# A fused four-layer graph kernel: one attention head of four transposed by VectorE and placed by DMAs in the last layer

## Chip, cores and metric

The kernel runs on one core of one Trainium2 chip. The metric is device time in microseconds, the median of several runs. The kernel before takes 1547.32 us (three runs, 1546.93 to 1550.23).

## The reference

Four graph layers act on x of shape (8 graphs, 1024 nodes, 128 channels), each followed by a residual sum and a layer norm. Only the last one is touched here. It is an attention with four heads of 32 channels, masked by the adjacency:

```python
qkv = h @ W                                   # W: 128 x 384
q, k, v = ...                                 # (8, 4 heads, 1024, 32) each
mask = jnp.where(adj == 0, -jnp.inf, 0.0)
scores = q @ k^T / np.sqrt(32) + mask         # 1024 x 1024 for each graph and head
out = softmax(scores) @ v
x = _layernorm(x + out)
```

## The kernel before, in words

All instructions are placed by hand, one program for each engine, with semaphores between them. `layer0` to `layer2` run first and are the same before and after. `layer3` (from line 1263) is the last layer.

**Steps.** A graph has 32 steps (`STEPS`). A step is one row tile (128 nodes) and one head: step `st` belongs to pair `ib = st // 8` of row tiles, head `h = st % 8 // 2`, tile `i2 = st % 2` of the pair. So eight steps make a pair of row tiles, and steps 0 and 1 of the eight are head 0. `walk` (line 211) lets every engine run its `step` function over all steps of all eight graphs; `at(st + k)` is the step `k` ahead, `at(st - k)` the one `k` behind, also over the border of a graph. Graphs 1 to 6 run in a loop whose body holds two graphs.

**One step's work**, by the line that records it:
- TensorE `scores` (L1455, three steps ahead): two matmuls of 512 columns into PSUM `pS`, of which there are two.
- VectorE `row_min` (L1576, two steps ahead): adds the mask, writes `e_s` in SBUF (four slots) and the row's minimum. It first waits for `s_ps`, and for the transposes that last read its `e_s` slot (`et_ps1`).
- ScalarE `exponential` (L1524, one step ahead): in place in `e_s`, with the row sum.
- TensorE `turn` (L1438): eight 128x128 transposes of `e_s` into two PSUM banks `pE[0]` and `pE[1]`, four in each.
- Evacuation: ScalarE copies `pE[0]` to `et` in SBUF (L1532); `pE[1]` is copied by VectorE (L1585) in six of eight steps and by ScalarE (L1536) in the other two (`BOTH`).

**A pair's work.** `attend` (L1469) multiplies the transposed tiles of the previous pair by the values, 64 small matmuls spread over steps 0, 2, 4 and 6 of the next eight; ScalarE copies the sum (L1542), TensorE turns it back (`turn_out`, L1481), VectorE's `finish` (from line 1588) scales it by the inverse row sums in two operations (L1600) and adds the residual, `statistics` follows, GpSimd normalises, and SyncE stores 128 KB (`store`, L1358). `et` has two buffers, one for each of two pairs.

**SyncE** (SP in the profile) issues all DMAs of the steady part, strictly in order. For each graph these are 16 copies within SBUF that stack k (`stack_k`, issued at step 14, line 1324, 32 partitions by 4 KB each) and twice 16 that stack q (`stack_q`, at steps 22 and 31, line 1328, 32 partitions by 2 KB each), and four stores (line 1361). At the start of the layer SP issues 12 first copies of k, 12 of q and 16 more by `stack_q(1)` before it enters `walk`; four of k and four of q come from ScalarE's queue.

Of the kernel before, what the change touches and what calls it, by code (L numbers as in the profile page):

```python
# [20 lines left out]
ALU = mybir.AluOpType  # L21
# [1241 lines left out]
def layer3(nc, keep, out):  # L1263
# [15 lines left out]
    PREP = {10: (X, 0), 11: (X, 1), 12: (K, 0), 13: (K, 1), 20: (Q, 0), 21: (Q, 1), 22: (V, 0), 23: (V, 1)}  # L1279
    ORDER = list(PREP.values())  # L1280
    NP = len(ORDER)
    BOTH = range(1, STEPS, 4)
    ATTEND = {0: [0, 1], 2: [2, 3], 4: [4, 5], 6: [6, 7]}
    LOADS = 16 * 4 * NH
    with ExitStack() as ctx:
        m = Mem(nc, ctx, "l3")
# [4 lines left out]
        q4 = m.sb("q4", [P, NH, N], F32R)  # L1291
        v_n = [m.sb(f"v_n{k}", [P, NT, C]) for k in range(2)]
        e_s = m.sb("e_s", [P, 4, N])
        rmin = m.sb("rmin", [P, STEPS])
        rsum, rinv = m.sb("rsum", [P, PAIRS, 2, NH]), m.sb("rinv", [P, 2, 2, NH])
        et = [m.sb(f"et{k}", [P, NH, NT, PW]) for k in range(2)]
# [7 lines left out]

        START = [p_prep[:], pS[0][:, 0, :], pS[0][:, 1, :], pS[1][:, 0, :], pS[1][:, 1, :], pE[0][:], pE[1][:], p_prep[:]]
        s = {n: m.sem(n) for n in (
            "passed", "sp_passed", "x_cur", "x_ps", "x_left", "hi_done", "first0", "first1", "first2", "first3", "k_in", "q_in0", "q_in1",
            "s_ps", "l_done", "e_done", "et_ps0", "et_ps1", "et_done0", "et_done1", "v_ps", "oT_done", "o_ps",
            "rinv0", "rinv1", "scaled", "turned_left", "y_done", "out_done0", "out_done1")}

        CREDIT = {"l_done": 2, "et_ps1": 4, "et_done0": 1, "et_done1": 1, "v_ps": 2, "x_cur": 1, "oT_done": 1, "o_ps": 2, "x_left": 1,
                  "out_done0": 16, "out_done1": 16}
        block = ctx.enter_context(nc.Block())

# [29 lines left out]
        @block.sync  # L1344
        def _(sp):
            def stack_k(b, par):

                done(sp, "x_left", b * NP + ORDER.index((K, 1)) + 1)
                for g in range(4):
                    for h in range(NH):  # L1350
                        load_k(sp, par, g, h, (hi_s, lo_s)[g % 2], s["k_in"])

            def stack_q(half):
                for g in range(4):
                    for h in range(NH):
                        load_q(sp, g, h, half, s[f"q_in{half}"])

            def store(b, v):  # L1358
                norm.wait_done(sp, b * PAIRS + v)
                sp.sem_inc(s["sp_passed"], 1)  # L1360
                sp.dma_start(out[bass.ds(b, 1), v * PW:(v + 1) * PW, :].rearrange("o (t p) c -> p (o t) c", p=P), y[:, v % 2])\
                    .then_inc(s[f"out_done{v % 2}"], 16)

            def step(at, st):
                if (behind := at(st - 15)) and behind[2] % 8 == 7:
                    store(behind[0], behind[2] // 8)
                if st == 14 and (later := at(st + STEPS)):
                    stack_k(later[0], later[1])
                if st == 22 and (later := at(st + STEPS)):
                    done(sp, "x_left", later[0] * NP + ORDER.index((Q, 1)) + 1)  # L1370
                    sp.sem_inc(s["sp_passed"], 1)
# [35 lines left out]
        def _(pe):  # L1407
# [51 lines left out]
            def attend(b, par, ib, tiles):  # L1459

                if 0 in tiles:
                    done(pe, "et_done0", b * STEPS + 8 * ib + 8)
                    done(pe, "et_done1", b * STEPS + 8 * ib + 8)
# [18 lines left out]
                last.then_inc(s["o_ps"], 1)  # L1482

            def step(at, st):
                if now := at(st):
                    turn(*now)
                if st in PREP and (later := at(st + STEPS)):
                    prepare(later[0], later[1], *PREP[st])
# [13 lines left out]
        def _(act):  # L1502
# [23 lines left out]

            def evacuate(b, par, st):
                ib, h, i2 = st // 8, st % 8 // 2, st % 2
                if st % 8 == 0:
                    free(act, "v_ps", b * PAIRS + ib)  # L1530
                done(act, "et_ps0", b * STEPS + st + 1)
                nc.scalar.copy(et[ib % 2][:, h, 0:4, i2 * P:(i2 + 1) * P], pE[0][:].rearrange("p (j i) -> p j i", i=P))\  # L1532
                    .then_inc(s["et_done0"], 1)
                if st in BOTH:
                    done(act, "et_ps1", b * STEPS + st + 1)
# [8 lines left out]
            def step(at, st):  # L1544
                if ahead := at(st + 1):
                    exponential(*ahead)
                if now := at(st):
# [12 lines left out]
        def _(dve):  # L1560
# [10 lines left out]
            def row_min(b, par, st):  # L1571
                ib, i2 = st // 8, st % 2
                done(dve, "s_ps", b * STEPS + st + 1)
                free(dve, "et_ps1", b * STEPS + st)
                dve.sem_inc(s["passed"], 1)
                nc.vector.tensor_tensor_reduce(out=e_s[:, st % 4, :], in0=pS[st % 2][:].rearrange("p a b -> p (a b)"),  # L1576
                                               in1=keep.neg_a[:, 2 * ib + i2, :], scale=1.0, scalar=3e38, op0=ALU.add, op1=ALU.min,
                                               accum_out=rmin[:, st:st + 1]).then_inc(s["l_done"], 1)

            def evacuate(b, par, st):  # L1580
                ib, h, i2 = st // 8, st % 8 // 2, st % 2
                if st % 8 == 0:
                    free(dve, "v_ps", b * PAIRS + ib)
                done(dve, "et_ps1", b * STEPS + st + 1)
                nc.vector.tensor_copy(et[ib % 2][:, h, 4:8, i2 * P:(i2 + 1) * P], pE[1][:].rearrange("p (j i) -> p j i", i=P))\  # L1585
                    .then_inc(s["et_done1"], 1)

            def finish(b, par, v):
                n, slot = b * PAIRS + v, v % 2
                two = slice(2 * v, 2 * v + 2)  # L1590
                nc.vector.reciprocal(rinv[:, slot], rsum[:, v]).then_inc(s["rinv0"], 1)
                dve.wait_ge(s["rinv0"], n + 1)
                nc.vector.tensor_tensor(rinv[:, slot], rinv[:, slot], keep.has_edge[:, two, None].broadcast_to([P, 2, NH]), ALU.mult)\
                    .then_inc(s["rinv1"], 1)
                dve.wait_ge(s["rinv1"], n + 1)
# [75 lines left out]
```

## Time and profile before

| | |
|---|---|
| median of three runs | 1547.32 us |
| the profiled execution's own time | 1547.39 us |
| its span, first to last instruction | 1545.6 us |
| TensorE busy / VectorE / ScalarE / GpSimd | 1415.1 / 1052.1 / 926.6 / 267.7 us |
| last layer, from its first transposes | about 954 us to the end |

A row of groups reads: line, engine, operation, what it writes `<-` what it reads, shapes, count, then busy time in us, mean ns of one, and the idle time before it. Matmuls overlap in their pipeline, so the mean ns of one is longer than busy time over count; the rate is the latter. PEld is the load of the weights, which overlaps. `SPq ... DMA_DIRECT2D` is the time in which SyncE issues a DMA, not the transfer. In the rows on DMA queues the figures are packets, MB and the share of 16 engines' time in that stretch.

### The profile page before, as it was taken

The numbers are of one execution on the slowest core, as the hardware profiler recorded it, in microseconds if no ns is written. First come the engines' busy times: TensorE is split into PE (matmuls) and PEld (weight loads), VectorE is DVE, ScalarE is ACT, GpSimd is POOL, SyncE is SP. The second block draws the span as 40 slices with busy tenths as digits, with TensorE's granted clock in tenths as the row PEclk, the third lists the DMA queues.
The fourth block names the chain that finished last, engine by engine and source line by source line (L and its number), as shares of the span: only waits on it lengthen the run. The fifth ranks groups of instructions, "written<-read, shape, count | busy, mean of one in ns | idle before, by whom it ended". The sixth has DMA issues, their size and how long they took to land. (4 is left out here: it accounts for less than half of the span.)

```text
span 1545.6 us, 28123 instructions
## 1 busy us (share of the span) xinstructions
PE 1415.1 (92%) x9396; PEld 1106.4 (72%) x9396; DVE 1052.1 (68%) x2145; ACT 926.6 (60%) x1682; POOL 267.7 (17%) x406
## 2 busy tenths in 40 slices
PE   5999999979999999999499653899999999999997
PEld 3788888858888888888388432666666666666665
DVE  5988888933341242331477774789888898889897
ACT  3666666642141142321423766789888998889896
POOL 1244434310010010100360013011111111111112
PEclk9999999999999999999799875899999999999999
DMA  7000000000000000000000000342332223231310
GB/s 221 1 1 1 0 0 0 0 25 1 1 0 0 0 0 0 0 0 0 13 1 1 0 0 19 91 92 61 81 71 64 63 66 73 53 84 41 89 39 15
DMA packets 39940, 48.98 MB, mean 32 GB/s; under 512 B 8480, under 2 KB 26272, under 8 KB 39840
## 3 DMA queue, kind: packets, MB, share of 16 engines
q1 hardware_dynamic: 39456, 46.89, 12.4%
q8 instruction: 59, 0.97, 0.3%
q10 hardware_dynamic: 384, 0.79, 0.2%
q14 instruction: 41, 0.34, 0.1%
HBM read 9.90 MB, written 4.19 MB: 9 GB/s over the span
## 5 line engine op out<-in xcount | busy, mean ns | idle before, releaser
L1576 DVE CUSTOM_DVE_ANT_0 l_e_s<-l_pS,keep_neg_a 128x1024 f32<-128x1024 f32 x256 | 311.8, 1218 | 30.2 <-PE l_pS L1455 24.5
L1524 ACT ACTIVATE l_e_s<-l_e_s,l_rmin 128x1024 f32<-128x1024 f32 x256 | 296.5, 1158 | 16.2 <-DVE l_rmin L1576 15.7
L1438 PEld LDWEIGHTS l_pE<-keep_ident,l_e_s 128*128 128x128 f32 x2048 | 221.3, 141 | 97.5 <-issue 83.0
L1438 PE MATMUL l_pE<-keep_ident,l_e_s 128*128 128x128 f32 x2048 | 279.5, 279 | 7.8 <-issue 2.3
L679 PE MATMUL l_ps<-graph_a2t,l_n_hi 128*128 128x512 f32 x512 | 201.0, 393 | 4.8 <-DVE l_n_lo L802 4.8
L679 PE MATMUL l_ps<-graph_a2t,l_n_lo 128*128 128x512 f32 x512 | 200.2, 391 | 0.0
L1455 PE MATMUL l_pS<-l_k,l_q 128*128 128x512 f32 x512 | 192.3, 457 | 8.0 <-DMA l_q<-l_lo_s 8.0
L1532 ACT COPY l_et<-l_pE 128x512 f32<-128x512 f32 x256 | 148.8, 581 | 32.5 <-PE l_pE L1438 30.3
L1585 DVE COPY l_et<-l_pE 128x512 f32<-128x512 f32 x192 | 132.0, 688 | 16.0 <-PE l_pE L1438 15.2
L1469 PE MATMUL l_pV<-l_et,l_v_n 128*32 128x256 f32 x2048 | 136.4, 385 | 0.0
L140 POOL TENSOR_TENSOR l_ln_ve<-l_ln_mv,l_ln_consts 128x2 f32<-128x2 f32 x64 | 12.8, 200 | 675.0 <-DVE l_ln_mv L127 675.0
L423 ACT ACTIVATE l_e_s<-l_e_s,l_rmin 128x1024 f32<-128x1024 f32 x64 | 73.8, 1152 | 86.8 <-DVE l_rmin L523 86.6
L372 PE MATMUL l_pV<-l_et,l_h_n 128*128 128x256 f32 x512 | 120.9, 379 | 1.7 <-DVE l_y L537 1.7
L679 PEld LDWEIGHTS l_ps<-graph_a2t,l_n_hi 128*128 128x128 f32 x512 | 96.7, 189 | 24.7 <-issue 5.0
L809 DVE TENSOR_TENSOR l_f_lo<-l_ps,l_f_hi 128x512 fp32r<-128x512 f32 x48 | 32.6, 691 | 116.0 <-ACT l_f_hi L761 116.0
L679 PEld LDWEIGHTS l_ps<-graph_a2t,l_n_lo 128*128 128x128 f32 x512 | 96.8, 189 | 19.8
L372 PEld LDWEIGHTS l_pV<-l_et,l_h_n 128*128 128x128 f32 x512 | 96.8, 190 | 17.0 <-issue 2.1
L1469 PEld LDWEIGHTS l_pV<-l_et,l_v_n 128*32 128x32 f32 x2048 | 53.7, 109 | 61.7 <-issue 38.0
L1455 PEld LDWEIGHTS l_pS<-l_k,l_q 128*128 128x128 f32 x512 | 80.6, 193 | 22.4 <-issue 18.9
L761 ACT ACTIVATE l_f_hi<-l_ps 128x512 fp32r<-128x512 f32 x48 | 27.9, 595 | 107.0 <-PE l_ps L679 106.8
L511 DVE TENSOR_TENSOR l_t_s<-l_pS,keep_neg_a 128x1024 f32<-128x1024 f32 x64 | 78.0, 1219 | 18.0 <-PE l_pS L359 17.8
L523 DVE CUSTOM_DVE_ANT_0 l_e_s<-l_e_s,l_t_s 128x1024 f32<-128x1024 f32 x64 | 78.9, 1233 | 0.2 <-DVE l_e_s L518 0.2
(225 smaller groups left out, 2581.4 us busy)
## 6 DMA issues: line engine op xcount, KB each, us to landing
l_q<-l_hi_s SPq DMA_DIRECT2D x128, 64.0 KB, 2.0
l_q<-l_lo_s SPq DMA_DIRECT2D x124, 64.0 KB, 2.0
l_k<-l_hi_s SPq DMA_DIRECT2D x56, 128.0 KB, 2.4
l_k<-l_lo_s SPq DMA_DIRECT2D x56, 128.0 KB, 2.4
keep_x_all<-in_x SPq DMA_DIRECT2D x8, 512.0 KB, 7.0
l_a_f<-in_adj SPq DMA_DIRECT2D x8, 512.0 KB, 10.4
out_x<-l_y SPq DMA_DIRECT2D x32, 128.0 KB, 1.8
l_k<-l_k SPq DMA_DIRECT2D x12, 128.0 KB, 2.8
```

The costliest lines, as they stand in the source:

```text
L372: last = nc.tensor.matmul(pV[:, 0, :], h_n[par][:, j, :], et[ib % 2][:, j, :], start=j == 0, stop=j == NT - 1)
L423: nc.scalar.activation(e_s[:, st % 4, :], e_s[:, st % 4, :], ACT.Exp, bias=rmin[:, st:st + 1], scale=-1.0, accum_out=rsum[:, st:st + 1]).t ...
L511: nc.vector.tensor_tensor(t_s[:, st % 4, :], pS[st % 2][:].rearrange("p a b -> p (a b)"), keep.neg_a[:, st, :], ALU.mult).then_inc(s["t_do ...
L523: nc.vector.tensor_tensor_reduce(out=e_s[:, st % 4, :], in0=e_s[:, st % 4, :], in1=t_s[:, st % 4, :], scale=1.0, scalar=3e38, op0=ALU.add, ...
L679: last = nc.tensor.matmul(bank(job)[:], v[:, at:at + P], keep.a2t[:, t, n * BANK:(n + 1) * BANK], start=t == 0 and k == 0, stop=t == NT - ...
L1438: last = nc.tensor.transpose(pE[k][:, j * P:(j + 1) * P], e_s[:, st % 4, (4 * k + j) * P:(4 * k + j + 1) * P], keep.ident[:])
L1455: last = nc.tensor.matmul(pS[st % 2][:, k, :], q4[:, h, at:at + P], k4[par][:, h, k * BANK:(k + 1) * BANK], start=True, stop=True)
L1469: last = nc.tensor.matmul(pV[h * HD:(h + 1) * HD, :], v_n[par][:, j, h * HD:(h + 1) * HD], et[ib % 2][:, h, j, :], start=j == 0, stop=j == ...
L1524: nc.scalar.activation(e_s[:, st % 4, :], e_s[:, st % 4, :], ACT.Exp, bias=rmin[:, st:st + 1], scale=-1.0, accum_out=rsum[:, st // 8, st % ...
L1532: nc.scalar.copy(et[ib % 2][:, h, 0:4, i2 * P:(i2 + 1) * P], pE[0][:].rearrange("p (j i) -> p j i", i=P))\
L1576: nc.vector.tensor_tensor_reduce(out=e_s[:, st % 4, :], in0=pS[st % 2][:].rearrange("p a b -> p (a b)"), in1=keep.neg_a[:, 2 * ib + i2, :] ...
L1585: nc.vector.tensor_copy(et[ib % 2][:, h, 4:8, i2 * P:(i2 + 1) * P], pE[1][:].rearrange("p (j i) -> p j i", i=P))\
```

## The change

Steps 0 and 1 of every eight (head 0, both tiles) no longer go to TensorE. VectorE transposes each half of `e_s` (128x512) in blocks of 32x32 into a new SBUF buffer `e_t`. A block transpose leaves the 32x32 blocks where they were, so SP then issues 16 DMAs for each half (4 source partition groups by 4 target groups), each of 32 partitions by four runs of 32 floats, which put the blocks into `et`. `e_t` has one buffer for each half, so a half is written again only when all 16 DMAs of it have landed (`et_in0`, `et_in1`). The remaining six steps of eight go over TensorE as before; ScalarE copies both banks in steps 3, 5 and 7, and VectorE the second bank in steps 2, 4 and 6. `attend` runs at steps 1 (tiles 0 to 3), 4 and 6. The scaling in `finish` becomes one operation. `sp_passed`, `scaled`, `rinv0` and `rinv1` go, with their increments merged into other semaphores.

```diff
-    BOTH = range(1, STEPS, 4)
-    ATTEND = {0: [0, 1], 2: [2, 3], 4: [4, 5], 6: [6, 7]}
+    BY_VECTOR = (0, 1)
+    BOTH = (3, 5, 7)
+    TURNS = 8 - len(BY_VECTOR)
+    ATTEND = {1: range(0, 4), 4: range(4, 6), 6: range(6, 8)}
+    MOVES = 16 * 16
...
+        e_t = m.sb("e_t", [P, HALVES, BANK])
...
+        def by_tensor(st):
+            return TURNS * (st // 8) + max(0, st % 8 - len(BY_VECTOR))
+        def by_vector(st):
+            return st - by_tensor(st)
+        GT, GV = by_tensor(STEPS), by_vector(STEPS)
...
+            def move_turned(b, par, st):
+                ib, i2 = st // 8, st % 8
+                if i2 == 0:
+                    free(sp, "v_ps", b * PAIRS + ib)
+                    sp.sem_inc(s["passed"], 1)
+                for k in range(HALVES):
+                    sp.wait_ge(s["e_t_done"], (b * GV + by_vector(st)) * HALVES + k + 1)
+                    blocks = e_t[:, k, :].rearrange("p (t q c) -> p t q c", q=4, c=HD)
+                    for q in range(4):
+                        for a in range(4):
+                            at = i2 * P + a * HD
+                            sp.dma_start(et[ib % 2][q * HD:(q + 1) * HD, 0, 4 * k:4 * k + 4, at:at + HD],
+                                         blocks[a * HD:(a + 1) * HD, :, q, :]).then_inc(s[f"et_in{k}"], 16)
...
@@ SP @@
             def step(at, st):
+                if st % 8 in BY_VECTOR and (now := at(st)):
+                    move_turned(*now)
                 if (behind := at(st - 15)) and behind[2] % 8 == 7:
                     store(behind[0], behind[2] // 8)
...
@@ TensorE @@
             def attend(b, par, ib, tiles):
...
+                    for k in range(HALVES):
+                        pe.wait_ge(s[f"et_in{k}"], MOVES * (b * GV + by_vector(8 * ib + 8)))
...
@@ TensorE @@
             def step(at, st):
-                if now := at(st):
+                if st % 8 not in BY_VECTOR and (now := at(st)):
                     turn(*now)
...
@@ VectorE @@
             def row_min(b, par, st):
                 ib, i2 = st // 8, st % 2
                 done(dve, "s_ps", b * STEPS + st + 1)
-                free(dve, "et_ps1", b * STEPS + st)
+                if st % 8 - 4 in BY_VECTOR:
+                    dve.wait_ge(s["e_t_done"], (b * GV + by_vector(st - 4) + 1) * HALVES)
+                elif not isinstance(b, int) or b * STEPS + st >= 4:
+                    done(dve, "et_ps1", b * GT + by_tensor(st - 4) + 1)
...
@@ VectorE @@
+            def turn(b, par, st):
+                n = b * GV + by_vector(st)
+                dve.wait_ge(s["e_done"], b * STEPS + st + 1)
+                dve.sem_inc(s["passed"], 1)
+                for k in range(HALVES):
+                    if not isinstance(n, int) or n > 0:
+                        dve.wait_ge(s[f"et_in{k}"], MOVES * n)
+                        dve.sem_inc(s["passed"], 1)
+                    nc.vector.transpose(e_t[:, k, :], e_s[:, st % 4, k * BANK:(k + 1) * BANK]).then_inc(s["e_t_done"], 1)
...
-                for i2 in range(2):
-                    nc.vector.tensor_tensor(y[:, slot, i2, :].rearrange("p (h d) -> p h d", d=HD),
-                                            p_prep[:, i2 * P:(i2 + 1) * P].rearrange("p (h d) -> p h d", d=HD),
-                                            rinv[:, slot, i2, :, None].broadcast_to([P, NH, HD]), ALU.mult)\
-                        .then_inc(s["turned_left" if i2 else "scaled"], 1)
+                nc.vector.tensor_tensor(y[:, slot].rearrange("p t (h d) -> p (t h) d", d=HD),
+                                        p_prep[:, 0:PW].rearrange("p (g d) -> p g d", d=HD),
+                                        rinv[:, slot].rearrange("p t h -> p (t h)")[:, :, None].broadcast_to([P, 2 * NH, HD]), ALU.mult)\
+                    .then_inc(s["turned_left"], 1)
...
@@ VectorE @@
             def step(at, st):
                 if ahead := at(st + 2):
                     row_min(*ahead)
-                if st not in BOTH and (now := at(st)):
+                if st % 8 in BY_VECTOR and (now := at(st)):
+                    turn(*now)
+                elif st % 8 not in BOTH and (now := at(st)):
                     evacuate(*now)
```

## Rows read from the trace of the kernel before

**Rows 1.** The page: span, and part 1, busy us, share and instructions.
```profile
span 1545.6 us, 28123 instructions
...
PE 1415.1 (92%) x9396; PEld 1106.4 (72%) x9396; DVE 1052.1 (68%) x2145; ACT 926.6 (60%) x1682; POOL 267.7 (17%) x406
```

**Rows 2.** Two graphs (64 steps): PE, PEld, DVE, ACT, POOL busy, granted clock, DMA share.
```profile
1127.13:1271.01 143.88, 140.30 (x1235) 96.50 (x1234) 125.26 (x257) 126.39 (x233) 18.61 (x35) 1.00 0.29 67
```

**Rows 3.** The page, part 5: the last layer's groups on TensorE and VectorE.
```profile
L1576 DVE CUSTOM_DVE_ANT_0 l_e_s<-l_pS,keep_neg_a 128x1024 f32<-128x1024 f32 x256 | 311.8, 1218 | 30.2 <-PE l_pS L1455 24.5
...
L1438 PE MATMUL l_pE<-keep_ident,l_e_s 128*128 128x128 f32 x2048 | 279.5, 279 | 7.8 <-issue 2.3
...
L1455 PE MATMUL l_pS<-l_k,l_q 128*128 128x512 f32 x512 | 192.3, 457 | 8.0 <-DMA l_q<-l_lo_s 8.0
...
L1585 DVE COPY l_et<-l_pE 128x512 f32<-128x512 f32 x192 | 132.0, 688 | 16.0 <-PE l_pE L1438 15.2
L1469 PE MATMUL l_pV<-l_et,l_v_n 128*32 128x256 f32 x2048 | 136.4, 385 | 0.0
```

**Rows 4.** Timeline of SP: start us, us, line, what it issues, count.
```profile
982.92 5.03 SPq L1328 DMA_DIRECT2D l_q<-l_lo_s  x8
1003.70 2.51 SPq L1324 DMA_DIRECT2D l_k<-l_hi_s  x4
...
1011.33 2.50 SPq L1324 DMA_DIRECT2D l_k<-l_lo_s  x4
...
1182.68 6.46 SPq L1328 DMA_DIRECT2D l_q<-l_hi_s  x8
1189.18 5.02 SPq L1328 DMA_DIRECT2D l_q<-l_lo_s  x8
...
1469.91 5.78 SPq L1328 DMA_DIRECT2D l_q<-l_hi_s  x8
1475.73 5.02 SPq L1328 DMA_DIRECT2D l_q<-l_lo_s  x8
```

**Rows 5.** One line's instructions (L1328, L1361): duration ns min/median/max; landing us.
```profile
L1328 SPq DMA_DIRECT2D l_q<-l_lo_s x124: 581/591/1101, 971.2 to 1480.2; - x124
...
DMA to landing us min/median/max: 1.9/2.0/4.4
...
L1361 SPq DMA_DIRECT2D out_x<-l_y x32: 372/388/407, 1022.6 to 1543.4; - x32
L1361 SPq FUSED_REGOPS  x24: 37/40/57, 1057.0 to 1469.3; - x24
```

**Rows 6.** DMA queue in 982.9:989 (q), 1078:1084 (k), 1057:1060 (store), 760.5:763.2 (4-byte runs).
```profile
q1 hardware_dynamic: 476, 0.65, 45.9%
...
q1 hardware_dynamic: 457, 1.24, 92.6%
...
q1 hardware_dynamic: 272, 0.13, 14.6%
...
q1 hardware_dynamic: 799, 0.01, 18.4%
```

**Rows 7.** Groups of VectorE over layers 0 to 2: a cast from SBUF to SBUF.
```profile
L1215 DVE CAST l2o_r_hi<-l2o_r_f 128x1024 fp32r<-128x1024 f32 x8 | 5.4, 680 | 1.3 <-ACT l2o_r_f L1173 1.3
```

**Rows 8.** Stretches of 4 us: PE, PEld, DVE, ACT, POOL busy, then granted clock, DMA share.
```profile
968.00:972.00 4.00, 2.05 (x4) 1.17 (x4) 1.78 (x3) 0.51 (x1) 0.00 (x0) 0.50 1.02 264
...
976.00:980.00 4.00, 3.43 (x24) 2.61 (x24) 3.75 (x7) 4.00 (x8) 0.00 (x0) 1.00 0.46 106
```

**Rows 9.** Timeline at the end: the last pair's weighted sums.
```profile
1534.07 3.66 PE L1469 MATMUL l_pV<-l_et,l_v_n 128*32 128x256 f32 x64
```

More of the change, by code:

```diff
@@ L1306, in layer3 @@
         s = {n: m.sem(n) for n in (
-            "passed", "sp_passed", "x_cur", "x_ps", "x_left", "hi_done", "first0", "first1", "first2", "first3", "k_in", "q_in0", "q_in1",
+            "passed", "x_cur", "x_ps", "x_left", "hi_done", "first0", "first1", "first2", "first3", "k_in", "q_in0", "q_in1",
             "s_ps", "l_done", "e_done", "et_ps0", "et_ps1", "et_done0", "et_done1", "v_ps", "oT_done", "o_ps",
-            "rinv0", "rinv1", "scaled", "turned_left", "y_done", "out_done0", "out_done1")}
-        CREDIT = {"l_done": 2, "et_ps1": 4, "et_done0": 1, "et_done1": 1, "v_ps": 2, "x_cur": 1, "oT_done": 1, "o_ps": 2, "x_left": 1,
+            "e_t_done", "et_in0", "et_in1", "rinv_done", "turned_left", "y_done", "out_done0", "out_done1")}
+        CREDIT = {"l_done": 2, "et_done0": 1, "et_done1": 1, "v_ps": 2, "x_cur": 1, "oT_done": 1, "o_ps": 2, "x_left": 1,
                   "out_done0": 16, "out_done1": 16}
@@ L1356, in stack_q @@
                         load_q(sp, g, h, half, s[f"q_in{half}"])
+            def move_turned(b, par, st):
[11 more added lines that the diff above has]
+                                         blocks[a * HD:(a + 1) * HD, :, q, :]).then_inc(s[f"et_in{k}"], 16)
             def store(b, v):
                 norm.wait_done(sp, b * PAIRS + v)
-                sp.sem_inc(s["sp_passed"], 1)
+                sp.sem_inc(s["passed"], 1)
                 sp.dma_start(out[bass.ds(b, 1), v * PW:(v + 1) * PW, :].rearrange("o (t p) c -> p (o t) c", p=P), y[:, v % 2])\
@@ L1370, in step @@
                     done(sp, "x_left", later[0] * NP + ORDER.index((Q, 1)) + 1)
-                    sp.sem_inc(s["sp_passed"], 1)
+                    sp.sem_inc(s["passed"], 1)
                     done(sp, "s_ps", (later[0] - 1) * STEPS + STEPS // 2)
@@ L1435, in turn @@
                 for k in range(2):
-                    free(pe, f"et_done{k}", b * STEPS + st)
+                    free(pe, f"et_done{k}", b * GT + by_tensor(st))
                     for j in range(4):
@@ L1461, in attend @@
                 if 0 in tiles:
-                    done(pe, "et_done0", b * STEPS + 8 * ib + 8)
-                    done(pe, "et_done1", b * STEPS + 8 * ib + 8)
+                    done(pe, "et_done0", b * GT + by_tensor(8 * ib + 8))
+                    done(pe, "et_done1", b * GT + by_tensor(8 * ib + 8))
+                    for k in range(HALVES):
+                        pe.wait_ge(s[f"et_in{k}"], MOVES * (b * GV + by_vector(8 * ib + 8)))
                     if ib == 0:
@@ L1528, in evacuate @@
                 ib, h, i2 = st // 8, st % 8 // 2, st % 2
-                if st % 8 == 0:
+                if st % 8 == len(BY_VECTOR):
                     free(act, "v_ps", b * PAIRS + ib)
-                done(act, "et_ps0", b * STEPS + st + 1)
+                done(act, "et_ps0", b * GT + by_tensor(st) + 1)
                 nc.scalar.copy(et[ib % 2][:, h, 0:4, i2 * P:(i2 + 1) * P], pE[0][:].rearrange("p (j i) -> p j i", i=P))\
                     .then_inc(s["et_done0"], 1)
-                if st in BOTH:
-                    done(act, "et_ps1", b * STEPS + st + 1)
+                if st % 8 in BOTH:
+                    done(act, "et_ps1", b * GT + by_tensor(st) + 1)
                     nc.scalar.copy(et[ib % 2][:, h, 4:8, i2 * P:(i2 + 1) * P], pE[1][:].rearrange("p (j i) -> p j i", i=P))\
@@ L1546, in step @@
                     exponential(*ahead)
-                if now := at(st):
+                if st % 8 not in BY_VECTOR and (now := at(st)):
                     evacuate(*now)
@@ L1578, in row_min @@
                                                accum_out=rmin[:, st:st + 1]).then_inc(s["l_done"], 1)
+            def turn(b, par, st):
[7 more added lines that the diff above has]
+                    nc.vector.transpose(e_t[:, k, :], e_s[:, st % 4, k * BANK:(k + 1) * BANK]).then_inc(s["e_t_done"], 1)
             def evacuate(b, par, st):
                 ib, h, i2 = st // 8, st % 8 // 2, st % 2
-                if st % 8 == 0:
+                if st % 8 == len(BY_VECTOR):
                     free(dve, "v_ps", b * PAIRS + ib)
-                done(dve, "et_ps1", b * STEPS + st + 1)
+                done(dve, "et_ps1", b * GT + by_tensor(st) + 1)
                 nc.vector.tensor_copy(et[ib % 2][:, h, 4:8, i2 * P:(i2 + 1) * P], pE[1][:].rearrange("p (j i) -> p j i", i=P))\
@@ L1590, in finish @@
                 two = slice(2 * v, 2 * v + 2)
-                nc.vector.reciprocal(rinv[:, slot], rsum[:, v]).then_inc(s["rinv0"], 1)
-                dve.wait_ge(s["rinv0"], n + 1)
+                nc.vector.reciprocal(rinv[:, slot], rsum[:, v]).then_inc(s["rinv_done"], 1)
+                dve.wait_ge(s["rinv_done"], 2 * n + 1)
                 nc.vector.tensor_tensor(rinv[:, slot], rinv[:, slot], keep.has_edge[:, two, None].broadcast_to([P, 2, NH]), ALU.mult)\
-                    .then_inc(s["rinv1"], 1)
-                dve.wait_ge(s["rinv1"], n + 1)
+                    .then_inc(s["rinv_done"], 1)
+                dve.wait_ge(s["rinv_done"], 2 * n + 2)
                 done(dve, "o_ps", n + 1)
```

## The prediction

> **What bounds the kernel now.** I read first the page's busy times: TensorE leads with 1415 of 1545.6 us [rows 1]. Then the busy time over two graphs of the last layer, the only one that the change touches: in 143.88 us TensorE is busy 140.30, ScalarE 126.39, VectorE 125.26 [rows 2]. So the layer runs at TensorE's pace, 143.88 / 8 = 17.98 us for each pair of row tiles (eight steps), and the two engines that would take over are only some 12% behind. Then SP's timeline, as the change adds DMAs to that queue: a burst of 8 copies within SBUF takes 5.02 us [rows 4]; the queue is free most of the time now. Last, what one DMA occupies on SP and on the DMA engines [rows 5, 6].
>
> **What goes.** 64 of 256 turns leave TensorE. A turn is 279.5 us / 256 = 1.09 us [rows 3], so TensorE loses 70 us, two turns or 2.18 us in each pair: 17.54 us of work become 15.4. On VectorE six copies of 0.69 us in a pair become three [rows 3], and ScalarE makes nine copies for ten. The single scaling operation replaces two on VectorE, which will be waiting anyway: nothing. The merged semaphores: nothing, no engine waits for another by them. `attend` keeps its 64 matmuls at 136.4 us / 2048 = 67 ns each.
>
> **What comes, 1: VectorE.** Two transposes of 128x512 in each of two steps. The trace has no block transpose. Bounds: a cast from SBUF to SBUF at 680 ns for 1024 columns gives 0.34 us for 512, the 1024-column minimum gives 1.22 [rows 3, 7]. I take the copy of 512 columns, 0.69 us [rows 3], as it has the same shape. The Trainium skill (VectorE: DVE Perf Modes, The three transpose paths) gives 311 ns on VectorE for 128x128 in bf16; an estimate by that page would be 1.24 us for our four blocks side by side. The sum would not move, since only two transposes lie on the path and that path has the slack computed below.
>
> **What comes, 2: SP.** 16 DMAs for each half, 32 for a step, 64 for a pair, 2048 in all. The nearest rows are the copies of q and k, which also go from SBUF to SBUF over 32 partitions: 591 ns at the median [rows 5], and from one to the next 2.51 us for four and 5.02 for eight, 0.63 us each [rows 4]. Some bursts are interrupted, as 6.46 us for eight [rows 4]. The timeline has 21 bursts of 16 behind the layer's start; the first takes 10.13 us, the last 10.84 [rows 4], and all of them 224.0, so 0.667 us each with the interruptions. The rows do not tell whether those come with the number of DMAs or with the loop; I take 0.65. Low bound: a store takes 0.388 us [rows 5], with some 40 ns to the next 0.43. High bound: below, from the engines' side.
>
> **What comes, 3: the DMA engines.** A move is 32 partitions by 4 runs of 128 bytes, 128 packets, 8 for each of 16 engines. A 4-byte packet took 18.4% x 16 x 2.7 us / 799 = 9.9 ns, a 512-byte one (the store) 14.6% x 16 x 3 us / 272 = 26 ns, and a 2 KB one of q (45.9% x 16 x 6.1 us = 44.8 us, of which 159 small packets at 9.9 ns, over 317) 136 ns [rows 6]. So a move needs between 0.08 and 0.21 us of each engine by the rows on either side of its size, and 1.09 us if a 128-byte run cost what 2 KB cost. I take the first: it lies under SP's 0.65. The Trainium skill (DMA: Bandwidth & Descriptors, Specifications) states that under 512 bytes a transfer does a read-modify-write; doubling 0.21 gives 0.41 by that rule, still under SP's time, but it is why I keep a chance for dearer packets.
>
> **Who waits.** SP's moves stand ahead of its stores and stacks, so these are queued behind. The one buffer for each half makes VectorE wait: at step 1 it needs the 16 DMAs of step 0's half, and then those of the second half. If T is the end of the first transpose, the second half of step 0 has landed at T + 32 x 0.65 + 2.0 (landing, [rows 5]) = T + 22.8. Behind that wait stand the row minima from step 4's on, so ScalarE and TensorE run dry too, since `e_s` and `pS` hold only a few steps. Then 0.69 for the transpose, and VectorE's rest of the pair: it works 125.26 / 8 = 15.66 us in a pair now [rows 2]; three copies (2.1) and the one minimum that lies inside the wait (1.2) off leaves 12.4. TensorE in this stretch has five turns, five scores at 0.75 and 32 matmuls at 0.067, 11.3 us, and 22.6 if it ran at half the clock throughout, which it does after idling: 0.50 (1.2 GHz) in a stretch with half its time idle, 1.00 (2.4 GHz) once it has worked again [rows 8]. Then 0.69 for the next pair's first transpose. VectorE's path from pair to pair: 22.8 + 0.69 + (12.4 to 22.6) + 0.69 = 36.6 to 46.8 us. **SP's path**: 64 x 0.65 = 41.6, with 0.1 us for the wait and the register operations (37 to 40 ns each [rows 5]) of each half 42.0, and 10.7 more in three pairs of four that have a stack burst. So SP sets the pace in three pairs of four at 52.7; in the fourth the two paths are near level, for which I add 1 us. The transposes taken from TensorE buy nothing then.
>
> **The sum**, along SP. The moves can begin when the first loads are issued: 982.92 + 5.03 = 988.0 [rows 4]; the first transpose is ready by then, as the steps have started. 2048 x 0.65 = 1331.2. The 21 bursts as they are, 224.0. 31 stores at 0.43, 13.3. 128 halves at 0.1, 12.8. Eight pairs' extra waits at 1, 8. Behind the last move: landing 2.0, then the chain from the last pair's 64 matmuls to the end, which takes 1545.6 - 1534.07 = 11.5 us now, and 3.7 more at half clock [rows 9]: 17.2. Together 988.0 + 1331.2 + 224.0 + 13.3 + 12.8 + 8 + 17.2 = 2594.5 us of span against 1545.6. The execution is 1.8 us longer than its span, and it lies within 0.1 of the median, so nothing is corrected for that: **2596 us**. Every 0.01 us of one issue is 20 us of it.
>
> **Rivals.**
> (A) *An issue is cheap*, 0.43 us, as for the store. SP: 27.9 a pair, 38.6 with a burst; VectorE's path 13.8 + 2.0 + 0.69 + 12.4 to 22.6 + 0.69, 30 to 40, middle 34.7. A graph 3 x 38.6 + 34.7 = 150.5, eight of them 1204, less 12 for the last, which has no bursts: 988 + 1192 + 17 + 2 = 2199 us. For it: the store has twice the packets of a move and is issued faster. Against: every copy within SBUF shows 0.59. 20%.
> (B) *A move costs more than a plain copy*, on SP for its 128 runs or on the engines, which bind from 0.65 / 8 = 81 ns a packet. At 0.85 us: 2596 + 2048 x 0.2 = 3006; at the bound of 1.09, 3497. For it: nothing in the trace is a short run inside SBUF. Against: 26 ns for 512 bytes. 15%.
> (C) *The issue is no limit, the landing is.* The DMA engines' 0.21 us is all that counts, so the path is VectorE's: 32 x 0.21 + 2.0 + 0.69 + 12.4 + 0.69 = 22.5 a pair, 988 + 32 x 22.5 + 19 = 1727 us. Against: k and q are issued at the same 0.63 us, with the engines busy 92.6% and 45.9% [rows 4, 6], so the issue has a price of its own. 3%. The Trainium skill (DMA: Bandwidth & Descriptors, Issuing engines are not separate DMA queues) says of the time to initiate a DMA that it is usually small relative to the DMA itself; by that rule this is the case to expect.
> (D) *Not slower*: the moves hide whole behind the other steps, and TensorE's 70 us are won, 1547 - 70 = 1477. Its place is VectorE's wait at step 1: it decides when SP's 64 issues fit into 17.98 us, under 0.28 us each, and VectorE's path 32 i + 15.8 does too, under 0.07. No issue in the rows is under 0.37. 1%.
> That head 0 does not go over VectorE at all, whatever the diff says, nothing supports: 1%, with no change.
>
> **The numbers.** Forecast 60% (issue 0.58 to 0.72: 2450 to 2740), A 20%, B 15%, C 3%, the rest 2%. The range takes in A whole and the lower part of B, up to 0.78 us: 2596 + 266, rounded to 2870; below 2180. A measurement tells some 0.2% from no change; faster by more 1%, within 1%, slower 98%.
>
> **What would show it.** Right: SP's timeline nearly solid with DMAs of about 0.6 us, a pair 42 to 53 us long, VectorE's transposes waiting for the moves by 15 to 20 us in each odd step, TensorE's busy share in the layer under 45% with the clock often at 0.50, the end bound to SP in the chain of waits. Wrong: SP idle between moves (A's or C's VectorE path), DMA engines over 80% busy or landing well over 2 us (B). The last layer's start and the layers before it must not move.

## The result and the profile after

| | before | after |
|---|---|---|
| median | 1548.78 us (1546.93 to 1550.64, four runs) | 2617.93 us (2613.28 to 2619.9, four runs) |
| ratio | | 1.6899, interval 1.6865 to 1.6933 |
| span of the profiled execution | 1545.6 us | 2616.7 us |

The time lies in the last layer alone: its first move is issued at 990.7 us, against 988.0 forecast from the first loads of before. The page of the kernel after, its busy times, the chain that ended last, the group of the new transposes and the issues of the new DMAs, which answer to [rows 1, 3, 5]:

```profile
PE 1489.4 (57%) x8884; PEld 1143.2 (44%) x8884; DVE 1081.3 (41%) x2145; ACT 921.7 (35%) x1650; POOL 268.3 (10%) x406
...
SPq 55%; issue 5%; PE 2%; DVE 0%; DMA 0%; ACT 0%; POOL 0%; DVEq 0%; POOLq 0%
...
L1625 DVE STREAM_TRANSPOSE l_e_t<-l_e_s 128x512 f32<-128x512 f32 x128 | 90.8, 710 | 962.0 <-DMA l_et<-l_e_t 962.0
...
l_et<-l_e_t SPq DMA_DIRECT2D x2048, 16.0 KB, 1.8
```

No engine is busy for more than 57% of the span, and SP's issuing holds 55% of the chain. VectorE stands idle for 962 us ahead of its transposes, all of it until moves landed, or 30 us a pair in the mean. TensorE has 512 matmuls fewer and is yet busy for 74 us more, at a lower clock. The same stretch views as [rows 2], for the layer and for one graph in it:

```profile
988.00:2600.00 1612.00, 614.38 (x4294) 410.58 (x4294) 521.16 (x1004) 490.07 (x878) 68.84 (x128) 0.67 0.23 42
1343.50:1548.00 204.50, 77.85 (x552) 52.09 (x552) 66.42 (x128) 62.46 (x112) 9.35 (x17) 0.68 0.24 44
```

TensorE is busy 38% of the layer at a mean granted clock of 0.67, and a graph takes 204.5 us where it took 72. The move's own line, as [rows 5] shows those of before:

```profile
L1384 SPq DMA_DIRECT2D l_et<-l_e_t x2048: 585/601/1892, 990.7 to 2602.1; - x187
...
  DVE l_e_t L1625: 962.0, 95
  PE l_pV L1502: 38.5, 10
...
DMA to landing us min/median/max: 1.8/1.8/3.9
```

And SP's timeline over a graph, as [rows 4]:

```profile
990.68 83.30 SPq L1384 DMA_DIRECT2D l_et<-l_e_t  x128
...
1343.51 41.84 SPq L1384 DMA_DIRECT2D l_et<-l_e_t  x64
1385.63 0.40 SPq L1390 DMA_DIRECT2D out_x<-l_y  x1
1386.15 5.57 SPq L1342 DMA_DIRECT2D l_q<-l_hi_s  x8
1391.75 5.02 SPq L1342 DMA_DIRECT2D l_q<-l_lo_s  x8
1397.07 41.41 SPq L1384 DMA_DIRECT2D l_et<-l_e_t  x64
1438.81 0.38 SPq L1390 DMA_DIRECT2D out_x<-l_y  x1
1439.50 43.61 SPq L1384 DMA_DIRECT2D l_et<-l_e_t  x64
```

SP is solid: 128 moves in 83.30 us are 0.651 us each, and in these rows whatever stands next in the queue starts within 0.4 us. A pair with a burst behind it takes 1397.07 - 1343.51 = 53.6 us, one without 42.4. What VectorE does meanwhile:

```profile
1408.73 0.71 DVE L1625 STREAM_TRANSPOSE l_e_t<-l_e_s 128x512 f32<-128x512 f32 x1 [20.17 <-DMA l_et<-l_e_t]
1419.13 0.71 DVE L1625 STREAM_TRANSPOSE l_e_t<-l_e_s 128x512 f32<-128x512 f32 x1 [9.70 <-DMA l_et<-l_e_t]
...
1434.74 0.70 DVE L1625 STREAM_TRANSPOSE l_e_t<-l_e_s 128x512 f32<-128x512 f32 x1
1439.86 0.71 DVE L1625 STREAM_TRANSPOSE l_e_t<-l_e_s 128x512 f32<-128x512 f32 x1 [4.41 <-DMA l_et<-l_e_t]
```

These are two waits for the two halves of one step, some 30 us, and then 15 us in which VectorE does the whole pair's other work. The first of them is as long as it is because a burst of 16 copies stands ahead of this pair's moves in SP's queue (1386.15 to 1396.77). Between the two halves of a step stand 16 moves, and 16 moves take SP 10.4 us.

### The profile page after: what moved, and what is told of

Read it like the earlier page. It is cut to its first block, busy times and chain, and to the rows that moved or that the text cites. A ratio compares the mean times of both kernels' runs of the same rounds, so it can differ in the third digit from the quotient of the medians.

```text
span 2616.7 us, 29787 instructions
## 1 busy us (share of the span) xinstructions
PE 1489.4 (57%) x8884; PEld 1143.2 (44%) x8884; DVE 1081.3 (41%) x2145; ACT 921.7 (35%) x1650; POOL 268.3 (10%) x406
## 4 chain that ended last, share of the span: by engine, by line
SPq 55%; issue 5%; PE 2%; DVE 0%; DMA 0%; ACT 0%; POOL 0%; DVEq 0%; POOLq 0%
SPq L1384 46%; SPq L1342 6%; SPq L1338 3%; PE l_pE L1469 1%; SPq L1390 0%; PE l_pV L1502 0%; PE l_pS L1486 0%; DMA l_et<-l_e_t 0%; PE l_p_prep L1461 0%; PE l_p_prep L1458 0%; PE l_pS L1461 0%; SPq L1379 0%; DVE l_lo_s L1601 0%; ACT l_hi_s L1553 0%; DVE l_et L1632 0%
## 5 line engine op out<-in xcount | busy, mean ns | idle before, releaser
L1469 PE MATMUL l_pE<-keep_ident,l_e_s 128*128 128x128 f32 x1536 | 261.4, 321 | 760.0 <-DVE l_et L1632 757.7
L1469 PEld LDWEIGHTS l_pE<-keep_ident,l_e_s 128*128 128x128 f32 x1536 | 213.0, 167 | 839.4 <-DVE l_et L1632 763.8
L1625 DVE STREAM_TRANSPOSE l_e_t<-l_e_s 128x512 f32<-128x512 f32 x128 | 90.8, 710 | 962.0 <-DMA l_et<-l_e_t 962.0
L1502 PE MATMUL l_pV<-l_et,l_v_n 128*32 128x256 f32 x2048 | 177.1, 492 | 108.5 <-issue 70.0
L1486 PE MATMUL l_pS<-l_k,l_q 128*128 128x512 f32 x512 | 213.0, 509 | 28.7 <-DVE l_rmin L1612 18.5
L1502 PEld LDWEIGHTS l_pV<-l_et,l_v_n 128*32 128x32 f32 x2048 | 75.6, 135 | 194.5 <-issue 182.2
L1565 ACT COPY l_et<-l_pE 128x512 f32<-128x512 f32 x192 | 111.5, 581 | 68.6 <-PE l_pE L1469 67.8
L1486 PEld LDWEIGHTS l_pS<-l_k,l_q 128*128 128x128 f32 x512 | 95.9, 224 | 58.3 <-DVE l_rmin L1612 35.1
L1454 PE MATMUL l_p_prep<-keep_ident,l_v_n 128*128 128x128 f32 x56 | 14.1, 403 | 114.3 <-DVE l_y L1646 114.3
```

The lines of the kernel that those rows point to most:

```text
L1486: last = nc.tensor.matmul(pS[st % 2][:, k, :], q4[:, h, at:at + P], k4[par][:, h, k * BANK:(k + 1) * BANK], start=True, stop=True)
L1625: nc.vector.transpose(e_t[:, k, :], e_s[:, st % 4, k * BANK:(k + 1) * BANK]).then_inc(s["e_t_done"], 1)
```

## The experiments

The theory is that each move costs SP some 0.65 us to issue, whatever it carries, and that the layer waits for SP. The rivals are a price for runs or bytes, a queue whose issues are cheap or shared, and the landing. Ratios are to the kernel before on the same chip.

### What a move costs: its issue or its packets

`e3_short_moves` keeps all 2048 moves and gives each one run a partition in place of four. Three quarters of head 0 are not carried (zero).

```diff
-    et[...][q * HD:(q + 1) * HD, 0, 4 * k:4 * k + 4, at:at + HD], blocks[a * HD:(a + 1) * HD, :, q, :]
+    et[...][q * HD:(q + 1) * HD, 0, 4 * k:4 * k + 1, at:at + HD], blocks[a * HD:(a + 1) * HD, 0:1, q, :]
```

> All 2048 moves, but each carries one run of 32 floats for each partition instead of four: 32 packets and 4 KB instead of 128 and 16 KB. The other tiles of head 0 in et hold zeros, so three quarters of that head are left out. Theory (the price is that of the issue, for each DMA): unchanged, 2600 to 2640 us. Rival (packets or bytes on the DMA engines set it): a quarter of the data, so the added 1070 us shrink to some 270, about 1820. Between them would be a price that grows with the shape.

Measured: 2582.39 us (one run). Its line for the moves, and the DMA queue over 30 us of moves; then the queue of the kernel after over 35 us of them:

```profile
L1384 SPq DMA_DIRECT2D l_et<-l_e_t x2048: 507/590/1861, 989.7 to 2565.6; - x187
...
q1 hardware_dynamic: 2256, 0.20, 5.1%
```

```profile
q1 hardware_dynamic: 7641, 0.87, 16.6%
```

A quarter of the packets and bytes takes 11 ns of 601 off the median issue, and 36 us (1.4%) off the time. The engines' share falls to a third, and nobody notices, as it had been 16.6%. So the price is SP's, for each DMA. A packet takes 16.6% x 16 x 35 us / 7641 = 12.2 ns in the mean (the queue counts some 14 small packets a move beyond its 128 runs), and a move some 0.10 us of each engine.

### Half the moves, and moves in other steps

`e6_one_step` sends only step 0 of eight over VectorE (1024 moves), `e11_steps_apart` steps 0 and 4 in place of 0 and 1 (2048 moves, with three other steps between the two).

```diff
-    BY_VECTOR = (0, 1)
+    BY_VECTOR = (0,)        # e6_one_step
+    BY_VECTOR = (0, 4)      # e11_steps_apart
```

> Only step 0 of every eight goes over VectorE, step 1 over TensorE again: 1024 moves, and VectorE's buffer is free again a pair later, so that it should never wait for a landing. Theory (SP's issue): 990 + 1024 x 0.66 + 224 for the bursts + 13 for stores + 8 + 17 = 1928 us (1900 to 1970), since 21 to 32 us of SP a pair are still over 17.98. Rival (VectorE's wait for the landing at the odd step is what costs, and SP's time would hide): about 1550.

> All 2048 moves as in the change, but steps 0 and 4 of eight go over VectorE (one tile of head 0, one of head 2) and not 0 and 1, so that VectorE's waits for a landing fall four steps apart. Theory (SP's issues in a row are the length of a pair, wherever the waits fall): 2600 to 2640 us as before. Rival (the two steps side by side make VectorE's wait the path): clearly less, 2100 to 2400.

Measured: 1948.83 and 2611.31 us (one run each). The first is 20.8 us over the middle of its expectation; 1024 moves fewer save 669 us, 0.653 us each. That VectorE would never wait for a landing was wrong: it waits 332 us in all, as its moves too are issued late, by a queue that hardly pauses. The second is within 0.3% of the kernel after, and SP issues a pair's moves as before:

```profile
1340.18 41.86 SPq L1384 DMA_DIRECT2D l_et<-l_e_t  x64
```

Where the moves stand in the pair does not matter while SP is full.

### Two queues

`e4_two_queues` issues the moves of half 1 from ScalarE's queue, in ScalarE's program at the place of its `evacuate`.

```diff
+                if st % 8 in BY_VECTOR and (now := at(st)):
+                    move_turned(act, 1, *now)      # and move_turned(sp, 0, ...) on SP
```

> The moves of the second half are issued by ScalarE's queue instead of SP's, all else as changed. Theory (each queue has its own price for an issue, and ScalarE pays it ahead of its exponentials): both halves land at T + 12.4 us, SP has 21.1 + 8 us a pair, ScalarE 15.2 + 20.2 = 35.4 and some waiting, so ScalarE sets some 39 us a pair: about 2250 us (2150 to 2350). Rival (the two queues share what generates the descriptors, as the first loads of the layer hint, where an issue on ScalarE's queue beside SP's took up to 0.95 us): little or nothing gained, 2500 to 2620.

Measured: 2449.62 us (one run), outside both ranges and between them. ScalarE's timeline over two steps, then SP's over the same time:

```profile
1300.44 11.22 ACTq L1357 DMA_DIRECT2D l_et<-l_e_t  x16
1311.77 1.15 ACT L1557 ACTIVATE l_e_s<-l_e_s,l_rmin 128x1024 f32<-128x1024 f32 x1 [12.73 <-issue]
...
1318.52 10.65 ACTq L1357 DMA_DIRECT2D l_et<-l_e_t  x16
1329.28 1.15 ACT L1557 ACTIVATE l_e_s<-l_e_s,l_rmin 128x1024 f32<-128x1024 f32 x1 [16.27 <-issue]
```

```profile
1294.53 5.00 SPq L1342 DMA_DIRECT2D l_q<-l_hi_s  x8
1299.57 5.67 SPq L1342 DMA_DIRECT2D l_q<-l_lo_s  x8
1305.52 23.31 SPq L1357 DMA_DIRECT2D l_et<-l_e_t  x32
```

Both queues issue at once, at 0.73 us (SP, over a stretch with ScalarE's second group in it) and 0.67 to 0.70 us. So each queue pays a price of its own, as the theory has it: the medians of one issue are 622 and 602 ns, against 601 with SP alone. SP is no longer full: it waits 392 us in all before its stores, where it waited 11. But ScalarE can't exponentiate while it issues, 22 us in a pair, and SP's half begins only behind its burst, at 1305.52, 5 us after ScalarE's. From one pair's moves to the next SP takes 46.6 us here (1305.52 to 1352.10), where 39 was expected. I read the 200 us missing to 2250 from these two; what each of them costs was not separated.

### Few moves: 1/16, by two queue orders

`e2_one_move` issues one of the 16 moves for each half, 128 in all; the rest of head 0 is not carried. If SP's price was all, this should nearly free the layer.

```diff
-    MOVES = 16 * 16
+    MOVES = 16
...
-                    for q in range(4):
-                        for a in range(4):
+                    for q in range(1):
+                        for a in range(1):
```

> The changed kernel with one DMA of the 16 for each half: 128 moves in all instead of 2048. The other 15 blocks' places in et hold zeros from a memset at the layer's start, so head 0 is left out of the attention but for one block in sixteen. Theory (SP's issue of 2048 DMAs at 0.65 us sets the pace, directly and through VectorE's wait): the 1920 moves taken away give back nearly all of the loss. Left is VectorE's path: 15.66 us a pair now, three copies of 0.69 less, four transposes of 0.71 more, and a wait of one issue and one landing less one row minimum, 1.3 us: 17.7 us a pair against 17.98, so about 1540 us (1500 to 1580). Rival (the transposes on VectorE and the new waits cost by themselves, whatever the moves): over 1700.

Measured: 1808.93 us, ratio 1.1683 (1.1663 to 1.1702): 128 issues at 0.65 are 83 us, and it is 259 slower than before. The theory in its bare form missed. SP's timeline shows what it left out, and VectorE's the wait that it makes:

```profile
1333.52 2.63 SPq L1338 DMA_DIRECT2D l_k<-l_hi_s  x4
...
1341.30 2.50 SPq L1338 DMA_DIRECT2D l_k<-l_lo_s  x4
1344.08 4.08 SPq L1384 DMA_DIRECT2D l_et<-l_e_t  x4
```

```profile
1335.87 1.30 DVE L1626 STREAM_TRANSPOSE l_e_t<-l_e_s 128x512 f32<-128x512 f32 x2
1346.13 1.42 DVE L1626 STREAM_TRANSPOSE l_e_t<-l_e_s 128x512 f32<-128x512 f32 x2 [7.83 <-DMA l_et<-l_e_t]
```

The first transposes are done at 1337.2 and their moves are issued at 1344.1, because a burst of 16 copies for the next graph, which nobody is in a hurry for, stands ahead of them in the queue. VectorE then waits 7.83 us for the landing. Three pairs in four have such a burst, and over the layer VectorE's waits for landings add up to 174.5 us.

`e9_pieces` is the same with each burst cut in two, the second half behind the pair's moves (the steps at which the other halves are issued are 17, 25 and 1).

```diff
-                if st == 14 and (later := at(st + STEPS)):
-                    stack_k(later[0], later[1])
+                if st in (14, 17) and (later := at(st + STEPS)):
+                    stack_k(later[0], later[1], range(2) if st == 14 else range(2, 4))
+                if st == 25 and (later := at(st + STEPS)):
+                    stack_q(0, range(2, 4))
...
```

> The kernel with 128 moves again (one in 16, head 0 mostly left out), but each stack burst of 16 copies is issued in two pieces of 8, the second one behind the next pair's moves. With 128 moves the run had come out at 1809 us and not at 1540: SP issued the moves of a pair 7 to 10 us late, as they stood behind a burst. Theory (the rest of that loss is the queue's order): half the burst ahead of the moves is 5 us, so some 5 us less in 21 to 24 pairs: 1690 to 1710 us. Rival (the rest is the packing of the engines' own work, with the transposes on VectorE): no change, 1790 to 1810.

Measured: 1700.49 us, ratio 1.0984 (1.0965 to 1.1003), as expected. Half of each burst out of the way is 108 us, and VectorE's waits for landings fall by the same, from 174.5 to 68.6 us. The order in the queue is a cost of its own.

### No moves: what TensorE's 70 us are worth

Three kernels leave the moves out altogether, so the part of `et` that they would fill stays zero; the third does not turn head 0 at all.

```diff
@@ SP, all three @@
-                if st % 8 in BY_VECTOR and (now := at(st)):
-                    move_turned(*now)
@@ e13_no_moves_apart @@
-    BY_VECTOR = (0, 1)
+    BY_VECTOR = (0, 4)
@@ VectorE, e14_no_moves_no_transposes @@
-                for k in range(HALVES):
...
-                    nc.vector.transpose(e_t[:, k, :], e_s[:, st % 4, k * BANK:(k + 1) * BANK]).then_inc(s["e_t_done"], 1)
+                dve.sem_inc(s["e_t_done"], HALVES)
```

> All moves and the waits for them go; VectorE still transposes head 0 of every pair, nothing is carried out of e_t, and head 0 of et stays zero (that part of the result is left out). If the moves and what stands around them on SP are the whole loss, TensorE's 70 us come in: 1547 - 70 = 1477, up to 1500. The rival, from the run with one move of sixteen and bursts in pieces (1700 us, TensorE waiting 44.6 us in 300 for VectorE's second bank): with steps 0 and 1 off TensorE the work is bunched, VectorE's copies come late and the layer stands at 1530 to 1600 even without moves.

> As the run without moves, with steps 0 and 4 in place of 0 and 1 (heads 0 and 2, tile 0; both heads of et are zero at first). If bunching costs, this one is faster than the one before by 2% or more, toward 1480; if not, the two agree within 0.5%.

> As the run without moves in steps 0 and 1 (1603 us), and VectorE's transposes go too: head 0 is scored, reduced and exponentiated, but never turned, and its part of et stays zero. If it was VectorE's 1.30 us of transposes in each of two neighbouring steps that made its copies late, the time falls under 1547, to 1480 to 1515. If it is the bunching itself (two steps without a turn, then six with one, ScalarE's double copies in steps 3, 5, 7), it stays above 1560.

Measured: 1602.98 us, ratio 1.0342 (1.0325 to 1.0359); 1566.79 us, 1.0113 (1.0096 to 1.013); 1532.29 us, 0.9891 (0.9872 to 0.9911). That the moves were the whole loss falls: with none, the kernel is still slower than before. VectorE over steps 0 to 3 of a pair in the first of them, then TensorE:

```profile
1324.85 1.30 DVE L1607 STREAM_TRANSPOSE l_e_t<-l_e_s 128x512 f32<-128x512 f32 x2
1326.07 1.19 DVE L1594 CUSTOM_DVE_ANT_0 l_e_s<-l_pS,keep_neg_a 128x1024 f32<-128x1024 f32 x1
...
1327.19 1.30 DVE L1607 STREAM_TRANSPOSE l_e_t<-l_e_s 128x512 f32<-128x512 f32 x2
...
1329.83 1.22 DVE L1594 CUSTOM_DVE_ANT_0 l_e_s<-l_pS,keep_neg_a 128x1024 f32<-128x1024 f32 x1
1330.97 0.69 DVE L1614 COPY l_et<-l_pE 128x512 f32<-128x512 f32 x1
```

```profile
1329.08 0.66 PE L1452 MATMUL l_pE<-keep_ident,l_e_s 128*128 128x128 f32 x4
1331.71 0.68 PE L1452 MATMUL l_pE<-keep_ident,l_e_s 128*128 128x128 f32 x4 [1.98 <-DVE l_et L1614]
```

VectorE has no gap over 0.14 us from 1324.85 to 1331.66. It does two transposes in each of two neighbouring steps and then `finish`, and its copy of step 2's second bank starts at 1330.97, so TensorE stands in the middle of step 3's turn for 1.98 us until that bank is free. Four 0.65 us transposes replace three 0.69 us copies in a pair, so VectorE's work did not get less, and it got bunched where TensorE waits for it. With the two steps apart the loss to before falls from 54 to 18 us; that is 2.3% less time, as expected for a cost of bunching, and nowhere near 1480. Without the transposes 15 of TensorE's 70 us come in: under 1547, as the first expectation has it, but short of its 1480 to 1515. What holds the other 55 stays open. The trace says where to look: TensorE's busy time in the layer falls by 42 us only (565.3 to 522.9), and it stands idle for 29 more. Ahead of its scores it now waits 29.0 us (8.0 before [rows 3]), 18.7 of them for VectorE's row minima to free `pS`, while VectorE waits 60.9 us for those scores (24.5 before). In 144 us of that kernel ScalarE is busy 125.33 us and TensorE 133.53.

### Fewer, larger moves by way of DRAM

The change needs 16 DMAs for a half, one for each source and target group of partitions. Through DRAM, 4 stores and 4 loads do for a whole step. `e7_by_dram` does that for steps 0 and 4 (512 DMAs); `e10_one_step_dram` for step 2 alone (256), its loads two steps behind the stores and `attend` again at steps 0, 2, 4 and 6. The cut is from the first.

```diff
+                for a in range(4):
+                    sp.dma_start(scratch[slot, :, :, a, :], e_t[a * HD:(a + 1) * HD, :].rearrange("r (m c) -> r m c", c=HD))
+                sp.wait_ge(s["e_t_out"], 64 * (n + 1))
+                for q in range(4):
+                    sp.dma_start(et[ib % 2][q * HD:(q + 1) * HD, h, :, i2 * P:(i2 + 1) * P], blocks[q])
```

> The same idea with 512 DMAs instead of 2048: VectorE transposes two steps of eight (0 and 4, one tile of head 0 and one of head 2) in one operation of 1024 columns, four DMAs write the blocks to DRAM, each from 32 partitions, permuted so that four more DMAs bring each target group of 32 partitions back in runs of 128 floats. The steps are four apart, so VectorE's one buffer is free before it is needed. SP: 16 DMAs at 0.43 to 0.6 and 8 for bursts and store, 15 to 18 us a pair; VectorE 15.66 - 2.06 + 2.4 = 16.0; TensorE 15.4; ScalarE 15.2. Theory (the price is the number of issues; with SP under the other engines the turns taken from TensorE count): 16.5 to 18 us a pair, 1500 to 1550 us. Rival (four queues near 16 us with their waits on each other can't be packed, or DMAs by way of DRAM are dearer than those inside SBUF): over 1560.

> One step of eight (step 2) goes over VectorE in one operation; four DMAs write its blocks to DRAM and four more, issued two steps later, bring them back: 256 DMAs in all, none of them ahead of something that waits soon, since the bursts stand at steps 6 and 7 and attend reads the tiles at step 8 or later. TensorE 17.54 - 1.09 = 16.45 us a pair, VectorE 15.66 - 1.38 + 1.24 = 15.5, ScalarE 15.8. Theory (moving a turn pays once SP has room and no wait for a landing is near): 16.9 to 17.5 us a pair against 17.98, 1513 to 1535 us. Rival (TensorE isn't the bound alone; the order of the steps is, so that an engine less busy buys nothing): 1545 to 1560 or more.

Measured: 1846.83 us, ratio 1.1929 (1.191 to 1.1947), and 1632.61 us, 1.0539 (1.0513 to 1.0564). Both missed, though far better than the kernel after. SP in the first:

```profile
1296.73 5.24 SPq L1342 DMA_DIRECT2D l_q<-l_hi_s  x8
1302.02 5.02 SPq L1342 DMA_DIRECT2D l_q<-l_lo_s  x8
1310.16 3.04 SPq L1383 DMA_DIRECT2D turned_blocks<-l_e_t  x4
1315.90 2.52 SPq L1394 DMA_DIRECT2D l_et<-turned_blocks  x4
1318.69 3.29 SPq L1383 DMA_DIRECT2D turned_blocks<-l_e_t  x4
```

SP waits from 1313.2 to 1315.9 for the stores to land (3.3 us from issue to landing) before it may load, and everything behind stands meanwhile. The issues are now 2 x 5.6 us a pair, no longer the limit, but the trip of store, landing and load is in line with the bursts, and VectorE waits 184 us in all until stores have landed. In the second the weighted sums on TensorE still waited for the loads, up to 3.9 us and 29 in all, and the 16-copy bursts stand ahead of the next pair's stores. What the 84 us of its loss divide into was not tried.

### The scaling alone

`e5_scaling_only` is the kernel before with the one scaling operation.

```diff
-                for i2 in range(2):
-                    nc.vector.tensor_tensor(y[:, slot, i2, :]..., p_prep[:, i2 * P:(i2 + 1) * P]..., rinv[:, slot, i2, :, None]...)
+                nc.vector.tensor_tensor(y[:, slot]..., p_prep[:, 0:PW]..., rinv[:, slot]...)
```

> The kernel before with the single scaling operation of finish alone. It saves VectorE 2 x 0.287 - 0.425 = 0.15 us in each of 32 pairs, 4.8 us, but TensorE is busy 97.5% of that layer and VectorE 87%. Theory (VectorE isn't the bound): no change, within 0.1% (1546 to 1550). Rival (it lies on the path between TensorE's turn_out and the next use of p_prep, in each pair): 3 to 5 us faster.

Measured: 1549.68 us, ratio 1.0005 (0.9996 to 1.0014). No difference, as the prediction has it for this part (here in the kernel before, where VectorE doesn't wait for moves).

## Why the prediction was right

The time was forecast at 2596 us and measured at 2618. Along SP, term by term, in the profiled execution:

- **Start**, 988.0: the first move is issued at 990.7. Miss of 2.7.
- **The moves**: 1331.2 for the issues, 12.8 and 8 for waits and pairs, 1352.0; SP's stretches of moves, over the whole timeline, add up to 1357. So 0.65 us an issue, taken from the q copies of before, was right within 1%, and that is where the forecast stands or falls. Rival A (0.43, as for a store) falls by this line, and rival B (a dearer move) by the same and by `e3_short_moves`.
- **Bursts and stores**, 224.0 and 13.3: with the gaps around them, what is left of 1612.0 us is 255. Between the moves of two pairs lie 11.2 to 14.1 us with a burst and 0.8 to 1.1 without, where 11.1 and 0.4 were reckoned. The bursts themselves add up to 217 us and the stores to 12, so the miss is in the gaps between one group of DMAs and the next, which the sum took at next to nothing. It is the largest, 18 us.
- **The end**, 17.2: 2616.7 - 2602.7 = 14.0. The four differences, 2.7 + 5 + 18 - 3, are the 22 us between 2594.5 and 2616.7; no two large ones cancel.
- **The DMA engines**: 0.08 to 0.21 us a move was the bound, 0.10 was measured, under SP's price by a factor of six. The rule of the Trainium skill on transfers under 512 bytes (DMA: Bandwidth & Descriptors, Specifications) was weighed and would not have altered the sum. Packets of 128 bytes took 12.2 ns in the mean, between the 9.9 of 4 bytes and the 26 of 512 [rows 6]; whether some of the 12.2 is such a penalty no run separates.
- **The VectorE transpose**: 0.71 us at 128x512 against 0.69 taken from the copy of that shape, and against the estimate of 1.24 worked out from the Trainium skill's 311 ns (VectorE: DVE Perf Modes, The three transpose paths). The measurement decides: in one instruction of 512 columns a 128x128 piece costs 0.18 us in float32, and not 0.31.
- **The landing**: 1.8 us against 2.0.
- **The waits**: I expected 15 to 20 us in each odd step. The two halves' waits add up to 20.3 where no burst stands ahead of the moves (10.67 and 9.63, at 1452 and 1463) and to 29.9 where one does (at 1408), and the even step's second half waits 3 to 4 us more. The step that reckoned VectorE's wait with SP free at its start was too small; it did not count, as the pair's length comes from SP.
- **TensorE** at 38% busy and a granted clock of 0.67 in the mean are as described (under 45%, often at 0.50).

The rivals show where the reasoning was weaker than the number. **C**, that only landing counts, was priced at 1727 us on VectorE's path with free issues. `e2_one_move` has nearly free issues and took 1809: the path forgot that the moves stand behind the bursts in SP's queue. **D**, priced at 1477, took it for granted that TensorE's 70 us would come in if the moves hid. `e12_no_moves` hides them wholly and takes 1603. VectorE does not get lighter and its work bunches; even with its transposes gone too it is 1532. The condition that I gave for D, an issue under 0.28 or 0.07 us, was thus not enough: with moves that cost nothing at all, this order of steps is still 54 us slower than before.

The loss as a staircase of medians: before 1547 to 1549; TensorE's turns gone and nothing in their place 1532; VectorE's transposes +71, 1603; one move of 16, +206, 1809 (108 of it by half of each burst ahead of the moves, as `e9_pieces` shows; VectorE's waits for landings are 174.5); the other 15 moves, 1920 x 0.65 = 1248 us of SP's time of which part fills time already lost, +809, 2618.

The merged semaphores were not run by themselves. Two buffers for each half of `e_t` in place of one were not tried either; they would move VectorE's wait and not SP's 42 us a pair, which is argued from the lines above and not shown.

## What to carry to other kernels

Count DMAs before bytes: a DMA inside SBUF cost its queue 0.6 us here, at 4 KB as at 16 and 64, so 64 of them in a stage of 18 us decide the time by themselves, wherever in the stage they stand. Ask of a queue also what stands ahead of the new work, for a burst without urgency can delay an urgent move by its whole length. And when work is taken off the busiest engine, put the gain on the books only after checking that the engine that takes it over has room in those very steps, not on average: here VectorE was busy 125 of 144 us, and two steps with 1.3 us more each sufficed to stop TensorE.

## What was not expected of the hardware

- Among copies inside SBUF the price of an issue hardly depends on what they carry: 601 ns at the median for 128 runs of 128 bytes, 590 for 32 such runs, 591 for 32 rows of 2 KB [rows 5]. With DRAM on one side it differs: 388 ns for the store of 128 KB [rows 5], 693 for stores of 32 partitions by 32 runs of 128 bytes (`e7_by_dram`), 608 for loads of 8 runs of 512 bytes for each partition. Why the largest is the cheapest, no run shows. The Trainium skill (DMA: Bandwidth & Descriptors, Issuing engines are not separate DMA queues) says that initiating DMAs on several engines at once only saves the sequencer's time to initiate them, which is usually small relative to the DMA. The first half agrees with `e4_two_queues`. The second does not hold for these moves: each takes 0.60 us of the sequencer, 0.10 us of each DMA engine, and 1.8 us from issue to landing.
- VectorE's transpose in 32x32 blocks takes 710 ns for 128x512 and 1243 for 128x1024 (`e7_by_dram`) in float32.
- TensorE's clock in the kernel after, in a stretch of work (1424 to 1430) and one of idleness (1446 to 1460), columns as [rows 2]:

```profile
1424.00:1430.00 6.00, 6.00 (x46) 4.49 (x45) 4.39 (x12) 5.24 (x10) 0.68 (x2) 0.83 0.16 25
1446.00:1460.00 14.00, 0.00 (x0) 0.00 (x0) 0.71 (x1) 0.00 (x0) 0.00 (x0) 0.52 0.17 25
```

The idle stretch stands at 0.52, nearly all of it at 1.2 GHz. The busy one, which comes after 30 us of idleness, is at 0.83 in the mean: its first 2 us stand at 0.50 and the rest at 1.00 (2.4 GHz). A turn (eight transposes) takes 1.53 us where the clock rises (1425.01) and 1.09 at 1427.94. So a long wait of TensorE for VectorE is followed by a slow piece. From these pieces I read its 74 us more of busy time with 512 matmuls fewer; the weighted sums, 2048 matmuls in both kernels, take 177.1 us for 136.4.
